# State-space convolution of the second layer: channels on partitions instead of tokens

**Profile.** The page is one execution under the profiler, slowest core; times in us unless marked ns, Lnnn a source line. Parts: engine busy times, 40 slices in busy tenths (PEclk is TensorE's granted clock), DMA queues, the critical chain, the costliest instruction groups (busy, mean ns, idle before and its releaser), DMA issues.

```text
span 187.0 us, 3593 instructions; the slowest of 8 cores (181.9 to 187.0 us)
## 1 busy us (share of the span) xinstructions
PE 148.8 (80%) x1395; PEld 106.3 (57%) x1396; DVE 115.5 (62%) x247; ACT 95.3 (51%) x197; POOL 68.2 (37%) x150
## 2 busy tenths in 40 slices
PE   0006997997789999879999994999999999899320
PEld 0006396443364984348874561986868996478200
DVE  0598999759969379774778328719351367410463
ACT  2784976899999892612205602332286312443101
POOL 3004786989899860678870000000004000000000
PEclk9999996999999999999999997599999996999975
DMA  5899994999960000399999910000000000000000
GB/s 148 239 291 330 235 149 92 237 274 219 152 105 0 4 4 0 86 264 194 263 249 184 323 77 0 4 0 4 0 2 0 4 0 0 4 0 0 0 0 28
DMA packets 5248, 19.45 MB, mean 104 GB/s; under 512 B 720, under 2 KB 1552, under 8 KB 4624
## 3 DMA queue, kind: packets, MB, share of 16 engines
q1 hardware_dynamic: 3504, 14.84, 27.5%
q0 software_dynamic: 1728, 4.39, 15.2%
HBM read 23.49 MB, written 0.13 MB: 126 GB/s over the span
## 4 chain that ended last, share of the span: by engine, by line
PE 58%; DVE 15%; ACT 13%; DMA 9%; issue 3%; SPq 1%; DVEq 0%; ACTq 0%
PE ps L427 15%; PE ps L489 8%; ACT arena L905 7%; DMA arena<-in_w_in 6%; PE ps L849 4%; PE ps L454 4%; DMA arena<-in_w_qr 4%; DVE arena L1256 2%; PE ps L830 2%; PE ps L608 2%; PE ps L688 2%; PE ps L546 2%; PE ps L713 2%; ACT U L905 2%; PE ps L819 2%
## 5 line engine op out<-in xcount | busy, mean ns | idle before, releaser
L908 ACT ACTIVATE arena<-ps 128x512 f32<-128x512 f32 (+3 forms) x33 | 15.3, 523 | 15.8 <-PE ps L694 6.2
L905 ACT ACTIVATE arena<-arena 128x512 f32<-128x512 f32 (+3 forms) x24 | 14.8, 640 | 11.0 <-DVE arena L1253 6.8
L489 PE MATMUL ps<-arena,dmat 128*32 128x384 bf16 (+2 forms) x264 | 14.9, 348 | 1.8 <-DVE arena L1256 1.8
L1673 POOL TENSOR_TENSOR arena<-arena 128x512 f32<-128x512 f32 (+1 forms) x3 | 2.8, 931 | 36.2 <-ACT arena L905 35.9
L454 PE MATMUL ps<-arena,cdiag 128*128 128x512 f32 x32 | 14.4, 595 | 2.0 <-DVE arena L1253 2.0
L1256 DVE TENSOR_SCALAR arena<-rep,consts 128x1536 bf16<-128x1536 bf16 (+2 forms) x21 | 12.9, 648 | 1.7 <-PE ps L489 1.6
L462 PE MATMUL ps<-wst,ones 128*128 128x1 f32 x4 | 0.9, 292 | 15.1 <-ACT arena L905 15.1
L1689 POOL DMA_DIRECT2D rep<-in_idx x12 | 7.0, 593 | 15.6 <-DMA arena<-in_w_out 8.1
L908 ACT ACTIVATE w_lut<-ps 128x460 f32<-128x460 f32 (+2 forms) x10 | 5.2, 525 | 12.2 <-PE ps L489 12.1
L1406 DVE SCALAR_TENSOR_TENSOR arena<-arena,params 128x512 f32<-128x512 f32 x12 | 11.5, 1006 | 0.0
L1673 POOL TENSOR_TENSOR s<-s 128x16 f32<-128x16 f32 (+2 forms) x42 | 10.3, 264 | 2.4 <-DVE s L1467 0.9
(11 more groups left out here) (281 smaller groups left out, 388.7 us busy)
## 6 DMA issues: line engine op xcount, KB each, us to landing
w_o<-in_w_o SPq DMA_DIRECT2D x2, 2048.0 KB, 11.5
arena<-in_w_q SPq DMA_DIRECT2D x1, 2048.0 KB, 23.4
rep<-in_idx POOLq DMA_DIRECT2D x4, 384.0 KB, 22.5
rep<-in_idx POOLq DMA_DIRECT2D x4, 345.0 KB, 10.8
rep<-in_idx POOLq DMA_DIRECT2D x4, 343.0 KB, 9.8
arena<-in_w_in SPq DMA_DIRECT2D x1, 1288.0 KB, 10.4
arena<-in_x SPq DMA_DIRECT2D x2, 512.0 KB, 8.1
U<-in_w_uqT SPq DMA_DIRECT2D x1, 768.0 KB, 13.0
```

Of the source, the lines that this page charges most:

```text
L489: last = mmul(ps[32 * g:32 * g + 32, bank[("w", c)], 0:w], dmat[:, 1 if signs else 0, m, p, :], plane[:, g, :], start=(m == 0 and p == 0), ...
L905: return nc.scalar.activation(out_, in_, func, **kw_)
L908: return nc.scalar.activation(out_, in_, ACT.Copy)
L1673: return g_.tensor_tensor(o, a, b_, op)
```

**Timings so far.**

- time, median of 3 runs: 188.4 us (188.28 to 189.27)
- the profiled execution's own time: 188.8 us
- its span on the slowest core (core 6): 187.0 us; the others 181.9 to 183.7 us
- busy: PE, DVE, ACT, POOL: 148.8, 115.5, 95.3, 68.2 us
- chain that ended last, by engine: PE 58%, DVE 15%, ACT 13%, DMA 9%, issue 3%
- mean granted clock of core 6: 0.944

**Reference program.**

```python
# second layer, mixer: x is (T=B=4, S=256, D=256)
K = 2 * einsum('hn,hnl->hl', C, exp(dtA * arange(4))).real    # (256 channels, 4 taps)
y[b] = sum(K[:, l] * x[b - l] for l in range(b + 1)) + D_param * x[b]
x = layernorm(x + y)
# second layer, cross attention: 16 query heads, 4 key heads of 128, RMS norm over the head dimension
k = rmsnorm(ctx @ Wk + bk) * kn_w;  v = ctx @ Wv + bv;  q = rmsnorm(x @ Wq + bq) * qn_w
x = layernorm(x + softmax(q k^T / sqrt(128) + mask) v @ Wo)
```

**Change tried.** The tokens are transposed on TensorE to channels on partitions (two 128x128 transposes per pass, one for each half of the channels). There VectorE adds the 4 taps, each a per-partition scalar, with the shift as an offset along the free axis: 2 tensor_scalar and 6 scalar_tensor_tensor operations on 128, 96, 64 and 32 columns, reading PSUM. Two more transposes bring the sum back to tokens on partitions in PSUM. The product on GpSimd, the two spreading matmuls, the two copies on ScalarE and the shifted identities in the constants (96 columns) are gone. The keys of the upper two heads move behind the first transposes; the squares of the keys are separated from the scaled copies of them, the copy of the transposed tokens comes ahead of the first key norm, and the upper scaled keys come after that norm.

```diff
...
 CONST, CONST_W = columns([
-    ("shift", (B - 1) * Q), ("ident", P), ("qcs", Q), ("kcos", SK), ("ksin", SK), ("kidx", SK), ("hsel", NH),
+    ("ident", P), ("qcs", Q), ("kcos", SK), ("ksin", SK), ("kidx", SK), ("hsel", NH),
     ("decay", 3), ("causal", Q), ("eye", 32), ("kq", PLANES), ("kb", PLANES), ("sgn", PLANES)])
...
         hT = words(U[:, OT * P:2 * OT * P], [OT, P])
-        s4m = words(U[:, 2 * OT * P:2 * OT * P + B * D], [B, D])
+        s4y = words(U[:, 2 * OT * P:2 * OT * P + KD * P], [KD, P])
         sq = words(U[:, 0:H * P], [B, H, Q])
         w_uvT = sb("w_uvT", [P, H, KVC])
         f_v = words(w_uvT[:, :, :].rearrange("p a b -> p (a b)")[:, 0:D], [D])
         cdiag_buf = sb("cdiag", [P, len(DIAGS) * TAPS * P])
         cdiag = words(cdiag_buf[:, :], [len(DIAGS), TAPS, P])
-        kk4 = words(w_uvT[:, :, :].rearrange("p a b -> p (a b)"), [B, D])
-        kkd = words(cdiag_buf[:, 0:B * D], [B, D])
         y_sb = cdiag_buf[:, 0:DI]
...
 
-            def s4_coefficients(n):
-
-                pe.wait_ge(done["s4_diag"], 1)
-                k = claim(("kk", n), (done["kk"], n + 1))
-                mmul(ps[:, k, :], ones[:, :], kkd[:, 2 * n:2 * n + 2, :].rearrange("p l d -> p (l d)"), start=True, stop=True).then_inc(mm["kk"], 1)
-
-            s4_coefficients(0)
-            s4_coefficients(1)
             probs_transposed("p0T", "p0", 1)
...
             keys(0, (0, 1))
+            pe.wait_ge(ln_x, 3)
+            k = claim("s4_in", (done["s4m"], KD))
+            for c in range(KD):
+                last = tr(ps[:, k, c * P:(c + 1) * P], x_a[:, c * P:(c + 1) * P], ident)
+            last.then_inc(mm["s4"], 1)
             keys(1, (0, 1))
-
             k = claim("s4", (ln_x, 4))
-            for l in range(B):
-                pe.wait_ge(done["s4m"], l + 1)
-                first = CONST["shift"][0] + Q * (B - 1 - l)
-                last = mmul(ps[:, k, 0:D], consts[:, first:first + P], s4m[:, l, :], start=(l == 0), stop=(l == B - 1))
+            for c in range(KD):
+                pe.wait_ge(done["s4m"], c + 1)
+                last = tr(ps[:, k, c * P:(c + 1) * P], s4y[:, c, :], ident)
             last.then_inc(mm["s4"], 1)
             for a in range(2):
-                pe.wait_ge(done["kv2"], a + 1)
+                pe.wait_ge(done["k2"], a + 1)
                 k = claim(("ksum", a), (done["k2_r"], a + 1))
...
 
-            def keys_out(a):
-
-                act.wait_ge(done["kw"], 1)
+            def key_squares(a):
+
                 act.wait_ge(mm["kv2"], a + 1)
                 for e in range(2):
-                    g, src = 2 * a + e, ps[:, bank[("k2", a)], e * B * SK:(e + 1) * B * SK]
-                    fn(kT[:, g, :], src, ACT.Identity, scale=kw[:, 0:1], bias=kw[:, 1 + g:2 + g])
-                    last = fn(k2s[:, a, e * B * SK:(e + 1) * B * SK], src, ACT.Square, bias=par("bk")[:, g:g + 1])
+                    last = fn(k2s[:, a, e * B * SK:(e + 1) * B * SK], ps[:, bank[("k2", a)], e * B * SK:(e + 1) * B * SK], ACT.Square,
+                              bias=par("bk")[:, 2 * a + e:2 * a + e + 1])
+                last.then_inc(done["k2"], 1)
+
+            def keys_out(a):
+
+                act.wait_ge(done["kw"], 1)
+                for e in range(2):
+                    g = 2 * a + e
+                    last = fn(kT[:, g, :], ps[:, bank[("k2", a)], e * B * SK:(e + 1) * B * SK], ACT.Identity, scale=kw[:, 0:1], bias=kw[:, 1 + g:2 + g])
                 last.then_inc(done["kv2"], 1)
...
 
-            def coefficients_out(n):
-                act.wait_ge(mm["kk"], n + 1)
-                copy(kk4[:, 2 * n:2 * n + 2, :].rearrange("p l d -> p (l d)"), ps[:, bank[("kk", n)], :]).then_inc(done["kk"], 1)
-
-            coefficients_out(0)
-            coefficients_out(1)
             for a in range(2):
...
             ln_rstd(3)
+            key_squares(0)
             keys_out(0)
-            keys_out(1)
+            key_squares(1)
             ln_rstd(4)
             def key_norm(a):
                 act.wait_ge(mm["ksum"], a + 1)
                 link(fn(k2s[:, a, :], ps[:, bank[("ksum", a)], :], ACT.Ln, scale=1.0 / HD, bias=eps[:, 1:2]))
                 fn(k2s[:, a, :], k2s[:, a, :], ACT.Exp, scale=-0.5).then_inc(done["k2_r"], 1)
 
+            xT_out(4)
             key_norm(0)
-            xT_out(4)
+            keys_out(1)
             key_norm(1)
...
 
-            for l in range(B):
-                dve.wait_ge(done["kk"], l // 2 + 1)
-                tt(s4m[:, l, :], x_a[:, :], kk4[:, l, :], ALU.mult).then_inc(done["s4m"], 1)
-
+            dve.wait_ge(done["s4_taps"], 1)
             dve.wait_ge(mm["s4"], 1)
+            src = ps[:, bank["s4_in"], 0:KD * P].rearrange("p (c t) -> p c t", c=KD)
+            summed = [chain(ts(s4y[:, c, :], src[:, c, :], s4k[:, c, 0:1], ALU.mult)) for c in range(KD)]
+            for l in range(1, B):
+                for c in range(KD):
+                    after(summed[c])
+                    ins = v.scalar_tensor_tensor(s4y[:, c, l * Q:], src[:, c, 0:(B - l) * Q], s4k[:, c, l:l + 1], s4y[:, c, l * Q:], ALU.mult, ALU.add)
+                    if l < B - 1:
+                        summed[c] = chain(ins)
+                    else:
+                        ins.then_inc(done["s4m"], 1)
+
+            dve.wait_ge(mm["s4"], 2)
             ln_stats(ps[:, bank["s4"], 0:D])
...
             link(tt(s4k[:, :, 0], s4k[:, :, 0], par("s4_d"), ALU.add))
-            link(g_.tensor_scalar(s4k[:, :, 0], s4k[:, :, 0], 1.0, None, ALU.add))
+            g_.tensor_scalar(s4k[:, :, 0], s4k[:, :, 0], 1.0, None, ALU.add).then_inc(done["s4_taps"], 1)
 
...
 
-            pool.wait_ge(done["y_q"], 1)
-            tt(kkd.rearrange("p l (c n) -> p l c n", c=KD), ident.unsqueeze(1).unsqueeze(1).to_broadcast([P, B, KD, P]),
-               s4k.rearrange("p c l -> p l c").unsqueeze(3).to_broadcast([P, B, KD, P]), ALU.mult).then_inc(done["s4_diag"], 1)
             pool.wait_ge(done["f_w"], 1)
...
```

More of the change, by code:

```diff
@@ L368, in decoder @@
         PE_STEPS = ["wsum", "qT", "scB", "xbc", "dt", "own", "C", "conv", "z", "kvc", "kr", "wql", "WVO", "xtok", "G", "F", "y",
-                    "w", "yqT", "mix", "xT", "qc", "lat", "rope", "s0", "p0T", "lat0", "o0", "kk", "gu", "down", "s4",
+                    "w", "yqT", "mix", "xT", "qc", "lat", "rope", "s0", "p0T", "lat0", "o0", "gu", "down", "s4",
                     "kv2", "ksum", "q2", "ssq", "s2", "p2T", "a2", "o2", "fT", "f"]
@@ L375, in decoder @@
                  "kvc", "krr", "wql", "WVO", "mask0", "sum", "xT", "ql", "rope", "sub0", "exp0", "p0", "p0T", "latT",
-                 "s4_exp", "s4_rot", "s4_sin", "s4_diag", "kk", "s4m", "dmat", "plane", "sign", "wout", "gate", "hT", "kw", "kv2", "v2", "k2_r", "kT", "qh", "sq", "rq_v", "rq", "sc2", "sub2", "exp2",
+                 "s4_exp", "s4_rot", "s4_sin", "s4_taps", "k2", "s4m", "dmat", "plane", "sign", "wout", "gate", "hT", "kw", "kv2", "v2", "k2_r", "kT", "qh", "sq", "rq_v", "rq", "sc2", "sub2", "exp2",
                  "p2", "p2T", "oT", "f_w", "f_q", "fT", "f_out"]
@@ L1110, in probs_out @@
                 copy(PT[:, 4 * n:4 * n + 4, :].rearrange("p i t -> p (i t)"), ps[:, bank[(mname, n)], :]).then_inc(done[dname], 1)
+            def key_squares(a):
+                act.wait_ge(mm["kv2"], a + 1)
+                for e in range(2):
+                    last = fn(k2s[:, a, e * B * SK:(e + 1) * B * SK], ps[:, bank[("k2", a)], e * B * SK:(e + 1) * B * SK], ACT.Square,
+                              bias=par("bk")[:, 2 * a + e:2 * a + e + 1])
+                last.then_inc(done["k2"], 1)
             def keys_out(a):
                 act.wait_ge(done["kw"], 1)
-                act.wait_ge(mm["kv2"], a + 1)
                 for e in range(2):
-                    g, src = 2 * a + e, ps[:, bank[("k2", a)], e * B * SK:(e + 1) * B * SK]
-                    fn(kT[:, g, :], src, ACT.Identity, scale=kw[:, 0:1], bias=kw[:, 1 + g:2 + g])
-                    last = fn(k2s[:, a, e * B * SK:(e + 1) * B * SK], src, ACT.Square, bias=par("bk")[:, g:g + 1])
+                    g = 2 * a + e
+                    last = fn(kT[:, g, :], ps[:, bank[("k2", a)], e * B * SK:(e + 1) * B * SK], ACT.Identity, scale=kw[:, 0:1], bias=kw[:, 1 + g:2 + g])
                 last.then_inc(done["kv2"], 1)
```

**Effect.** Change in run time: -1.2%.

| | before | changed |
|---|---|---|
| time, median of 11 runs each | 188.4 us | 187.57 us |
| lowest and highest | 187.18, 189.27 us | 184.78, 192.36 us |
| ratio to the kernel before | | 0.9883, 95% interval 0.984 to 0.9926 |
| span of the slowest core in the profiled execution (core 6 in both) | 187.0 us | 184.9 us |
| the eight cores' spans | 181.9 to 187.0 us | 179.3 to 184.9 us |

By the medians of all runs the ratio is 0.9956 here (187.57 / 188.4), and 0.9926 in that second, larger comparison (187.5 / 188.9).

The account below looks back on a forecast made before the run. TensorE was taken to bound both places that change. Gains of 0.95 us (matmuls), 0.1 us (constants) and 0.2 us (convolution), less 0.6 us given back, made about -0.6 us: 187.8 us, between 186.6 and 189.2 us.

Parts of the forecast that it names:

- the likeliest case: Whole kernel: time within 0.5% of the kernel before, chance 0.46; faster by over 0.5% had 0.36, slower 0.18.
- The matmuls' worth: Tap coefficients on TensorE's chain: 1.98 us of spreading matmuls removed, 0.95 us gained, as the next matmuls await ScalarE's copy.
- The smaller constants: Load of the constants: being smaller, it may give another 0.1 us.
- The convolution: Normalised tokens to sum: transposes and eight VectorE operations (1.7 to 2.2 us) replace shifted matmuls; gain 0.2 us, perhaps none.
- the rival that had them run one after the other in 2.8 us: Convolution: dependent VectorE operations without overlap, late keys stalling queries by 1.2 us; 189.4 us; slower overall had chance 0.18.
- What ScalarE gives back: Ahead of the query squares: first key norm and second scaled keys make them about 0.6 us late; TensorE loses that.

**Why the prediction was wrong in size.**

The prediction took 0.95 us for the matmuls that spread the coefficients, 0.1 us for smaller constants and 0.2 us for the convolution as gains, 0.6 us as given back by ScalarE, and so 187.8 us, 0.6 us under the kernel before; the likeliest case was no change beyond 0.5%. The ratio measured is 0.9883 (0.984 to 0.9926), which is 186.2 us from 188.4 us, under the range of 186.6 to 189.2 us. The median of 187.57 us lies in it.

**Main cause.** The change is faster because two fp32 matmuls of 512 columns are gone from TensorE's chain. With only these, their copies and their product taken out of the kernel before, and the old convolution kept, the mean core span (the mean over all runs and the eight cores) fell from 183.15 to 181.74 us, as far as with the whole change (181.80 us). With them put back into the changed kernel it was 183.54 us, and nothing of the gain was left.

**The matmuls' worth: right.** The prediction had 0.95 us of their 1.98 us come back, since the matmuls behind them also need ScalarE's copies. The stretch from the first latent queries to the first latent output shrank from 21.5 to 20.5 us on every core, and ScalarE's four copies run without a gap up to that output. TensorE now waits 0.42 us for the probabilities from VectorE, which the prediction did not name, and 0.26 us for the fourth copy; the fourth copy is what sets the end.

**The smaller constants: nothing to see of the 0.1 us.** The input weights, which are issued behind the constants, landed 10.8 us after their issue, against 10.4 us before, and the first latent queries began at 81.5 us in the mean of eight cores, against 81.3 us.

**The convolution: right.** From tokens ready to the sum in PSUM it took 2.79 us, where it was 3.04 us, against a forecast gain of 0.2 us; the eight VectorE operations took 1.75 us, within the 1.7 to 2.2 us that were forecast. They ran on the two halves of the channels in turn, so that each waited for the one before the last, and they overlapped by some 0.08 us each (2.33 us of durations in 1.75 us), against the rival that had them run one after the other in 2.8 us.

**What ScalarE gives back: mis-sized, and the first step that failed.** The prediction had ScalarE bring the first squares of the queries 0.6 us late, and TensorE lose that. The mechanism was right. Before, ScalarE was idle for 1.70 us ahead of the first squares of the queries; now the first key norm and the upper scaled keys stand there, and TensorE, dense behind it, pays. But it pays 0.36 us (3.67 us before and 4.03 us after, from the first query matmul to the first sum of squares), not 0.6 us. The prediction added durations, 1.3 us for the norm and 1.0 us for the keys, and took off the 1.70 us of idle time. But from the start of the norm to the start of what follows the keys it was 2.15 us (138.85 to 141.00 us), and the squares themselves start 0.09 us before the operation ahead of them ends: 2.15 - 0.09 - 1.70 = 0.36 us. An operation that does not need the result of the one ahead starts about 0.1 us before that ends: two scaled keys of 562 ns took 1.01 us together. The Trainium skill, "ScalarE: Activation LUTs", under "What ACT_TABLE_LOAD costs", has back-to-back activations overlap by about 93 ns; the trace agrees (2 x 562 - 1010 = 114 ns). In a single run, moving the scaled keys ahead of the key norm took away the 0.29 us wait for their PSUM bank and gained nothing (4.01 us from the first query matmul to the first sum, where the changed kernel has 4.03 us), so the bank was not what limited it.

From the down projection to the first sum of squares the change so costs 0.1 us (14.53 us before, 14.63 us after, core 6) instead of the 0.4 us forecast.

**What was not in the prediction: TensorE's clock.** The two terms give -1.0 + 0.1 = -0.9 us, and the mean core span fell by 1.35 ± 0.24 us. The rest, 0.45 us with the same error, goes with a higher mean granted clock: 0.9597 ± 0.0013 against 0.9564 ± 0.0007 on the same chip. An estimate of what that is worth: over the cores of all runs of a kernel a core's span falls by about 1.7 us for each 0.01 of its mean clock, so 0.0033 is about 0.5 us. The drops lie behind the first layer's second residual sum, where TensorE waits for the norm and then for the weights' planes: there the clock falls to 1.2 GHz (0.50 in a stretch of 3 us) on some cores, and a core loses 1.4 to 1.7 or about 2.9 us. Over all profiles 19 of 24 cores had a drop in the kernels whose latent stretch takes 21.5 us, and 14 of 32 in those where it takes 20.5 us. One execution says little here, as they had 6, 6 and 7 drops with the longer stretch and 3, 1, 4 and 6 with the shorter, but the mean clock over all runs of each kernel that was run more than once agrees: 0.9530 to 0.9565 with the longer, 0.9597 to 0.9612 with the shorter. The Trainium skill, "TensorE: Matmul & The Clock Gate", under "What's actually happening", says that the clock follows how busy the array has been of late and that the same kernel differs from run to run, as it depends on where the activity falls in the observation; the trace agrees in that cores with the same instructions had 1.00, 0.89 and 0.77 for the same 15 us.

Open: why a latent stretch that is 1 us shorter makes drops rarer. TensorE's work in the coefficients' place is not needed for them: with TensorE idle there instead (1.76 us of waiting), the kernel had drops on 7 of 8 cores and a mean clock of 0.9530 over its 6 runs. And the time of eight cores is that of the slowest, and the ratio rests on 4 runs of the changed kernel. So of the 1.6 us by which the ratio beats the forecast, 0.3 us stands on the chain and 0.45 us in the clock; the remaining 0.85 us is not in the means over all cores and runs, and luck in the drops is its likeliest source, which no run shows. A second comparison of the two kernels, with 12 and 28 runs, had medians of 187.5 and 188.9 us, 1.4 us apart.

**What to carry to other kernels.**

Before rewriting an operation for a gain at its own place, look for what the old form made necessary elsewhere: here the convolution itself came out even, and all that was won was its preparation, two fp32 matmuls earlier on the chain. Price that by the next thing that its follower waits for: 1.98 us removed were worth 1.0 us. When the kernel's time is the slowest of eight cores and a clock drop costs a core 1.4 to 2.9 us, compare stretches core by core and means over cores; the 1.0 us stood on every core, while the ratios of whole times lay between 0.988 and 1.008 for kernels with that same stretch.

**What the runs showed of the hardware.**

- A VectorE operation with a per-partition scalar that reads fp32 from PSUM took 346 ns for 128 columns, 307 for 96, 273 for 64 and 240 ns for 32: shifting work out of it saves little, about 1.1 ns a column.
- Equal instructions, a different clock: in 15 us from the same place of the program, with 12.4 us of TensorE busy time on each, the records of three cores of one execution hold 196, 160 and 128 matmuls, at a granted clock of 1.00, 0.89 and 0.77. Busy time does not show a clock drop.
- While GpSimd multiplied (1.52 us from 98.80 us), a bf16 tensor_scalar of VectorE that began 0.10 us later took 1.91 us, and 0.69 us in the kernels where GpSimd did nothing then. The Trainium skill, "SBUF — State Buffer", under "Who interferes with whom", has VectorE in its two-port modes and GpSimd share a port pair, which whoever issues first holds for the whole instruction; this agrees to 0.2 us: 1.52 + 0.69 - 0.10 = 2.11 us would be full blocking, 1.91 us was measured. It cost TensorE nothing to be seen here: TensorE was waiting for the GpSimd result itself.
